# Cross stage of a decoder block: the score banks as two tensors of two banks, two maxima of eight heads per tile in place of four of four heads

## The chip, the core and the metric

The kernel runs on one core of one Trainium2 chip. TensorE (PE in the profile; PEld are its weight loads), VectorE (DVE), ScalarE (ACT), GpSimd (POOL) and SyncE (SP, which issues DMAs here) each run their own queue in order and wait for one another through semaphores. The metric is the device time of one execution in microseconds (us); the median of three runs before the change is 1945.37 us (1944.71 to 1945.51).

## The reference

```python
x = x + _L0_attn_ref(_layernorm(x, axis=-1), ...)                    # causal attention over the first axis
x = x + _L0_xattn_ref(_layernorm(x, axis=-1), ctx_1024, ctx_1024, mask_BxS2_bf1, ...)
x = x + _L0_ffn_ref(_layernorm(x, axis=-1), ...)
return x

def _L0_xattn_ref(q, k, v, attention_mask, Wq, bq, Wk, bk, Wv, bv, Wo, bo):   # N_HEADS = 16, HEAD_DIM = 32
    ...
    scores = jnp.einsum('bnlh,bnph->bnlp', qm, km) / np.sqrt(HEAD_DIM).astype(np.float32)
    mask = attention_mask[:, None, None, :]
    scores = jnp.where(mask, scores, MASK_FILL)
    attn = jax.nn.softmax(scores, axis=-1)
    out = jnp.einsum('bnlp,bnph->bnlh', attn, vm)
    ...
    return out @ Wo.T + bo
```

x is 4 x 2048 x 512 in fp32, the context of the cross attention 4 x 128 x 512. The softmax of the cross attention runs over 128 context positions for each of 16 heads.

## The kernel before

The first stage (`first_block`, up to about 900 us of the span) computes the self attention and writes its result to a scratch tensor in DRAM. The change does not touch it. The second stage (`cross_block`) computes the cross attention and the feed-forward part. It walks over 16 steps j = 0 to 15 of 512 tokens (with a lead-in step -1 and two trailing steps 16 and 17), and each step over four tiles t = 0 to 3 of 128 tokens. `run_steps` writes out steps -1 to 2 and 15 to 17 one by one and runs steps 3 to 14 in a hardware loop of six passes with two steps each. In the written-out steps the counts of the semaphore waits are constants; in the loop they are register values, and a queue then holds small register instructions (named L55 in the profile) between the others.

The order on each engine is the order in which the code is written; nothing reorders it. All stages of a tile are pipelined over several tiles: while one tile's scores are computed, the output projection of the tile before, the norm and transposes of earlier tiles and the feed-forward part of the step before go on between them.

For one tile t the cross attention goes as follows.

1. PE writes the scores of 16 heads x 128 positions into the four PSUM banks `sc` (L1234 puts the mask in, L1242 adds 48 products). The last four of the 48 matmuls finish one bank each and raise `scored` by one each.
2. DVE takes the negated maximum of each head from the banks (`tops(g)`, L1419): four TENSOR_REDUCE of 512 elements per partition, each for the 4 heads of one bank, each raising `topped`. Between `tops(0)` and `tops(1)` stands BN_STATS (L1426) of an earlier tile's x2, between `tops(1)` and `tops(2)` its BN_AGGR (L1431) and variance `vare` (L1433).
3. ACT takes the exponential (L1346): 16 ACTIVATE per tile, one per head, with the row sum through the accumulator. Before each group g of four it waits for `topped` to have reached that group.
4. PE transposes the 16 heads' probabilities (L1309) in four groups into the four `ring` banks, ACT (L1319) and DVE (L1386) take each group out as a high and a low half. Before the next tile's scores PE waits until all four groups of exponentials are done.

After its four maxima DVE has, in this order: `out` (L1440, the feed-forward result, which frees a `ring` bank), the normalisation of the previous tile's attention (L1447, L1451), for t = 0 and 1 the statistics `stats_c` of the next step (L1457), for t = 1 and 2 the low halves of two transposes `xT_c` (L1386), the residual (L1476), `x2T` and `aT_c` (L1386), and the four `pT` (L1386). POOL waits for `vare`, takes its power -0.5 (L1169) and makes `xn2` in two passes (L1171, L1175, printed as `xn`), which PE transposes (L1219) into `x2T`. The `ring` banks go round by a fixed table (`TURNS`): for t = 1 and 2 the bank of the output projection `wo` (L1214) is the one that `out` used, so PE waits there for DVE L1440; the third transposed group of probabilities (L1309) uses the bank of `x2T`, so PE waits there for DVE's `x2T`.

Of the kernel before, what the change touches and what calls it, by code (L numbers as in the profile page):

```python
# [21 lines left out]
F32 = mybir.dt.float32  # L22
# [7 lines left out]
P = 128  # L30
# [6 lines left out]
C = 128  # L37
# [13 lines left out]
def wait(eng, sem, count):  # L51

    if isinstance(count, int) and count <= 0:
        return
    eng.wait_ge(sem, count)  # L55
# [41 lines left out]
def has(j, shift=0):  # L97

    return not isinstance(j, int) or 0 <= j + shift < TILES
# [900 lines left out]
def head_of(slot):  # L1000

    return 4 * (slot % 4) + slot // 4
# [17 lines left out]
def cross_block(nc, x1_dram, scratch, w_in, b_in, out, keep):  # L1020

    with ExitStack() as stack:
        def sb(name, shape, dt=F32):
            return stack.enter_context(nc.sbuf_tensor(name, shape, dt))

        def sem(name):
            return stack.enter_context(nc.semaphore(name))
# [9 lines left out]
        ones = sb("ones", [P, P], F32R)  # L1037
# [19 lines left out]
        ntop = sb("ntop", [P, H])  # L1057
# [5 lines left out]
        stats2, mv2, vare2, rstd2 = (sb(f"{n}_2", sh) for n, sh in  # L1063
                                     (("stats", [P, 6]), ("mv", [P, 2]), ("vare", [P, 1]), ("rstd", [P, 1])))

        sc = [stack.enter_context(nc.psum_tensor(f"sc{m}", [P, 512], F32)) for m in range(4)]
        ring = [stack.enter_context(nc.psum_tensor(f"ring{i}", [P, 512], F32)) for i in range(4)]

        psum = {k: sem(f"psum_{k}") for k in TURNS_OVER}
# [10 lines left out]
        scored, topped, exped, summed = sem("scored"), sem("topped"), sem("exped"), sem("summed")  # L1080
# [121 lines left out]
        def _(pe):  # L1202
# [19 lines left out]
            def step(j, p):  # L1222
                for t in range(R):
                    cols = slice(t * P, (t + 1) * P)
                    if has(j):

                        if t == 0:
                            wait(pe, taken["q"], 4 * (j + 1))
                            wait(pe, k_in, 32 * (j + 1))

                        wait(pe, exped, 16 * j + 4 * t)
                        for i in range(4):
                            part = slice(DH * i, DH * (i + 1))
                            nc.tensor.matmul(sc[i][:, :], ones[part, :],  # L1234
                                             fill[part, :].rearrange("p (o c) -> p o c", o=1).to_broadcast([DH, 4, C]),
                                             start=True, stop=False)
                        for n, (a, b) in enumerate(PASSES):
                            for m in range(DK):
                                for i in range(4):
                                    part = slice(DH * i, DH * (i + 1))  # L1240
                                    done = n == 2 and m == DK - 1
                                    last = nc.tensor.matmul(sc[i][:, m * C:(m + 1) * C], q[a][part, m, cols],  # L1242
                                                            kt[part, b, m, :], start=False, stop=done)
                                    if done:
                                        last.then_inc(scored, 1)
# [33 lines left out]
                    if t == 3 and active(j, "s", 0):  # L1279

                        wait(pe, taken["x2T"], 4 * j)
                        for i in range(2):
                            dst = bank(j, p, ("s", i))
                            part = slice(2 * P * i, 2 * P * (i + 1))
# [31 lines left out]
        def _(act):  # L1316
# [4 lines left out]
            def step(j, p):  # L1321
# [10 lines left out]
                for t in range(R):  # L1332
                    for g in range(4):
                        if g == 3 and t in (1, 2) and has(j, 1):
                            for i in (2 * t - 2, 2 * t - 1):
                                if i == 0:
                                    wait(act, psum["q"], 4 * (j + 1))
                                take_hi(j, p, "xT", i, xT[0][:, :, i * P:(i + 1) * P])
                        if has(j):

                            wait(act, topped, 16 * j + 4 * t + g + 1)
                            wait(act, psum["pT"], 16 * j + 4 * t - 3 + g)
                            if g == 0:
                                wait(act, taken["pv"], 4 * j + t - 1)
                            for h in range(4 * g, 4 * g + 4):
                                last = nc.scalar.activation(prob[:, h, :], sc[g][:, (h % 4) * C:(h % 4 + 1) * C],  # L1346
                                                            ACT.Exp, bias=ntop[:, h:h + 1],
                                                            accum_out=total[:, t % 2, head_of(h):head_of(h) + 1])
                            last.then_inc(exped, 1)
# [31 lines left out]
        def _(dve):  # L1381
# [6 lines left out]
            def step(j, p):  # L1388
# [17 lines left out]
                for t in range(R):  # L1406
                    two, one = active(j, "x2T", t), has(j, 1) and t < 2
                    part = slice(2 * t, 2 * t + 2)
# [3 lines left out]
                    def tops(g):  # L1412

                        if not has(j):
                            return
                        wait(dve, scored, 16 * j + 4 * t + g + 1)
                        if g == 0:
                            wait(dve, exped, 16 * j + 4 * t)
                        nc.vector.tensor_reduce(ntop[:, 4 * g:4 * g + 4], sc[g][:, :].rearrange("p (h c) -> p h c", c=C),  # L1419
                                                AX.X, ALU.max, negate=True).then_inc(topped, 1)  # L1420


# [7 lines left out]
                    if two:  # L1430
                        nc.vector.bn_aggr(mv2[:, :], stats2[:, :]).then_inc(mv2_done, 1)  # L1431
                        wait(dve, mv2_done, over2)
                        nc.vector.tensor_scalar(vare2[:, :], mv2[:, 1:2], EPS, None, ALU.add).then_inc(var2_done, 1)  # L1433
                    tops(2)
                    tops(3)
                    if active(j, "out", t):
                        wait(dve, psum["out"], TURNS_OVER["out"](j, t))
                        if t == 0:
# [146 lines left out]
```

## Time and profile before

| | |
|---|---|
| median of 3 runs | 1945.37 us |
| profiled execution, time | 1944.82 us |
| profiled execution, span | 1943.0 us |
| PE busy | 1721.7 us (89%) |
| DVE busy | 1565.6 us (81%) |
| ACT busy | 1000.7 us (52%) |
| POOL busy | 1018.2 us (52%) |
| DVE L1419, the maxima | 256 instructions, 170.2 us |
| ACT L1346, the exponentials | 1024 instructions, 362.3 us |

The span is what the trace covers; the execution's own time is 1.8 us longer. Busy shares are means over the two stages and over steps with different limits. The chain that ended last is, in shares of the span, 30% PE, 14% DVE, 6% issue and 3% ACT. In the timeline a bracket behind a row gives the idle time of the engine before it and what ended it. Rows of the timeline merge equal neighbours (x2, x4), and a row of DVE or ACT can begin a little before the one ahead of it has ended, since the engines overlap the end of one instruction with the start of the next.

### The profile page before, as it was taken

The numbers are of one execution on the slowest core, as the hardware profiler recorded it, in microseconds if no ns is written. First come the engines' busy times: TensorE is split into PE (matmuls) and PEld (weight loads), VectorE is DVE, ScalarE is ACT, GpSimd is POOL, SyncE is SP. The second block draws the span as 40 slices with busy tenths as digits, with TensorE's granted clock in tenths as the row PEclk, the third lists the DMA queues.
The fourth block names the chain that finished last, engine by engine and source line by source line (L and its number), as shares of the span: only waits on it lengthen the run. The fifth ranks groups of instructions, "written<-read, shape, count | busy, mean of one in ns | idle before, by whom it ended". The sixth has DMA issues, their size and how long they took to land.

```text
span 1943.0 us, 39562 instructions
## 1 busy us (share of the span) xinstructions
PE 1721.7 (89%) x14022; PEld 1422.4 (73%) x14022; DVE 1565.6 (81%) x2287; ACT 1000.7 (52%) x3134; POOL 1018.2 (52%) x739
## 2 busy tenths in 40 slices
PE   5799999999999999936899898988988889989975
PEld 4578888888888888724777777776777777767764
DVE  5598888888888888773688887887887878878874
ACT  3332232223322223113677776776777767767771
POOL 3466666666666666654356543563446434644422
PEclk8899999999999999966999998998998989989997
DMA  5401111111111110031111011110111111101101
GB/s 174 136 1 44 44 44 44 44 47 54 49 43 43 43 44 22 23 119 51 41 41 63 18 57 58 58 50 26 57 58 40 42 53 57 63 19 57 35 18 44
DMA packets 55796, 98.30 MB, mean 51 GB/s; under 512 B 5296, under 2 KB 13616, under 8 KB 55600
## 3 DMA queue, kind: packets, MB, share of 16 engines
q1 hardware_dynamic: 53728, 94.12, 14.4%
q8 instruction: 112, 1.84, 0.4%
q10 hardware_dynamic: 1872, 1.66, 0.3%
q14 instruction: 84, 0.69, 0.1%
HBM read 58.80 MB, written 36.96 MB: 49 GB/s over the span
## 4 chain that ended last, share of the span: by engine, by line
PE 30%; DVE 14%; issue 6%; ACT 3%; POOL 1%; DVEq 1%; POOLq 0%; ACTq 0%
PE ring L1214 19%; PE sc L1242 4%; PE ring L1309 3%; DVE ntop L1419 3%; ACT prob_c L1346 2%; DVE stats_c L1457 2%; DVE x2T L1386 2%; PE ring L1267 1%; PE sc L1234 1%; DVE stats L1426 1%; PE ring L1219 1%; DVE x L1440 1%; DVE pT L1386 1%; DVE x L1476 1%; ACT x2T L1319 1%
## 5 line engine op out<-in xcount | busy, mean ns | idle before, releaser
L401 PE MATMUL qb<-wqkv,xT 128*128 128x512 f32 x2304 | 553.1, 394 | 4.9 <-DVE wqkv L825 4.9
L401 PEld LDWEIGHTS qb<-wqkv,xT 128*128 128x128 f32 x2304 | 430.2, 189 | 94.0 <-DVE wqkv L825 5.1
L1346 ACT ACTIVATE prob_c<-sc,ntop 128x128 f32<-128x128 f32 x1024 | 362.3, 392 | 155.0 <-DVE ntop L1419 155.0
L1169 POOL TENSOR_TENSOR rstd<-vare,half_c 128x1 f32<-128x1 f32 x64 | 35.2, 549 | 467.5 <-DVE vare L1433 467.5
L1214 PE MATMUL ring<-wqkv,aT_c 128*128 128x512 f32 x768 | 201.9, 414 | 39.7 <-DVE x L1440 39.7
L1346 ACT ACTIVATION_READ_ACCUMULATOR prob_c<-sc,ntop 128x1 f32 x1024 | 237.1, 232 | 0.0
L312 POOL TENSOR_TENSOR prod_pool<-v,prob 128x1024 f32<-128x1024 f32 x64 | 174.9, 2732 | 85.5 <-DVE prob L751 79.8
L582 ACT ACTIVATE qk<-qb 128x512 f32<-128x512 f32 x128 | 76.3, 596 | 269.6 <-PE qb L401 269.6
L1419 DVE TENSOR_REDUCE ntop<-sc 128x4 f32<-128x512 f32 x256 | 170.2, 688 | 51.2 <-PE sc L1242 37.7
L490 PE MATMUL ob<-wout,aT 128*128 128x512 f32 x768 | 192.2, 400 | 10.7 <-DVE aT L781 10.7
L1214 PEld LDWEIGHTS ring<-wqkv,aT_c 128*128 128x128 f32 x768 | 145.5, 196 | 75.8 <-DVE x L1440 36.0
L1214 PE MATMUL ring<-xT_c,wqkv 128*128 128x512 f32 x768 | 185.4, 400 | 1.4 <-DVE xT_c L1386 1.4
L1309 PE MATMUL ring<-ident,prob_c 128*128 128x128 f32 x1024 | 148.5, 281 | 27.8 <-DVE x2T L1386 13.7
L582 ACT ACTIVATE v<-qb 128x512 f32<-128x512 f32 x64 | 38.3, 599 | 260.2 <-PE qb L401 255.5
L490 PEld LDWEIGHTS ob<-wout,aT 128*128 128x128 f32 x768 | 142.2, 190 | 39.6 <-DVE aT L781 11.1
L1214 PEld LDWEIGHTS ring<-xT_c,wqkv 128*128 128x128 f32 x768 | 144.6, 190 | 36.0 <-DVE xT_c L1386 1.8
L1386 DVE TENSOR_TENSOR pT<-ring,pT 128x512 f16<-128x512 f32 x256 | 158.7, 681 | 3.4 <-ACT pT L1319 3.3
L1309 PEld LDWEIGHTS ring<-ident,prob_c 128*128 128x128 f32 x1024 | 114.5, 143 | 56.0 <-issue 41.7
L1319 ACT ACTIVATE pT<-ring 128x512 f16<-128x512 f32 x256 | 146.1, 608 | 11.7 <-PE ring L1309 7.3
L687 DVE TENSOR_TENSOR prod<-qk 128x512 f32<-128x512 f32 (+1 forms) x64 | 136.6, 2135 | 0.3
L353 POOL TENSOR_TENSOR xres<-x_tile,bout 128x512 f32<-128x512 f32 x64 | 120.1, 1907 | 2.4 <-POOL attn L322 2.0
L1242 PEld LDWEIGHTS sc<-kt,q 32*128 32x128 f32 x3072 | 105.0, 199 | 13.9 <-issue 11.6
(139 smaller groups left out, 3228.4 us busy)
## 6 DMA issues: line engine op xcount, KB each, us to landing
x_tile<-in_x SPq DMA_DIRECT2D x16, 1024.0 KB, 5.4
x_scratch<-xres SPq DMA_DIRECT2D x16, 1024.0 KB, 4.3
x_tile<-x_scratch SPq DMA_DIRECT2D x16, 1024.0 KB, 7.7
out<-x SPq DMA_DIRECT2D x64, 256.0 KB, 2.0
kt<-k_scratch SPq DMA_DIRECT2D x16, 512.0 KB, 3.3
v_c<-v_scratch SPq DMA_DIRECT2D x16, 256.0 KB, 3.9
raw<-in_wqkv SPq DMA_DIRECT2D x3, 1024.0 KB, 6.9
k_scratch<-xT SPq DMA_DIRECT2D x8, 256.0 KB, 5.5
```

The source lines that it names most:

```text
L312: nc.gpsimd.tensor_tensor(prod_pool[:, :, :].rearrange("p s (h d) -> p (s h) d", d=DH), v[:, s:s + 2, :].rearrange("p s (h d) -> p (s h) d ...
L353: last = nc.gpsimd.tensor_tensor(xres[p][:, t, :], x[p][:, t, :], bout[:, :], ALU.add)
L401: last = nc.tensor.matmul(qb[g % 4][:, :], xT[p][a][:, k, t * P:(t + 1) * P], wqkv[b][:, k, c * D:(c + 1) * D], start=(n == 0), stop=(n == ...
L490: last = nc.tensor.matmul(ob[t % 2][:, :], aT[t % 2][a][:, k, :], wout[b][:, k, :], start=(n == 0), stop=(n == 11))
L687: nc.vector.tensor_tensor(prod[:, 0:n, :], qk[:, 1, 0:n, :], qk[:, 0, t:t + 1, :].to_broadcast([P, n, D]), ALU.mult).then_inc(qk_mul, 1)
L1214: last = nc.tensor.matmul(dst, s, m, start=(n == 0), stop=(n == len(terms) - 1))
L1242: last = nc.tensor.matmul(sc[i][:, m * C:(m + 1) * C], q[a][part, m, cols], kt[part, b, m, :], start=False, stop=done)
L1309: last = nc.tensor.transpose(dst[:, h * P:(h + 1) * P], prob[:, 4 * g + h, :], ident[:, :])
L1319: nc.scalar.activation(dst, ring[bank_of(p, (kind, i))][:, :], func, **kw).then_inc(hi[kind], 1)
L1346: last = nc.scalar.activation(prob[:, h, :], sc[g][:, (h % 4) * C:(h % 4 + 1) * C], ACT.Exp, bias=ntop[:, h:h + 1], accum_out=total[:, t % ...
L1386: nc.vector.tensor_tensor(dst, src, hi_part, ALU.subtract).then_inc(taken[kind], 1)
L1419: nc.vector.tensor_reduce(ntop[:, 4 * g:4 * g + 4], sc[g][:, :].rearrange("p (h c) -> p h c", c=C), AX.X, ALU.max, negate=True).then_inc(t ...
```

## The change

The four one-bank tensors become two tensors of two banks each (`sc_pair`); `sc[i]` are views of the same four banks, so PE and ACT address what they did. DVE's `tops` is called twice per tile instead of four times: `tops(0)` reads the first pair of banks (8 heads, 1024 elements per partition) and waits for the second bank to be scored, `tops(1)` reads the second pair and waits for the fourth. `topped` now rises twice per tile, and ACT waits for one rise before groups 0 and 1 and for two before groups 2 and 3. `tops(2)` and `tops(3)`, which stood between `vare` and `out`, are gone.

```diff
-        sc = [stack.enter_context(nc.psum_tensor(f"sc{m}", [P, 512], F32)) for m in range(4)]
+        sc_pair = [stack.enter_context(nc.psum_tensor(f"sc{m}", [P, 2, 512], F32)) for m in range(2)]
+        sc = [sc_pair[m // 2][:, m % 2, :] for m in range(4)]
...
-                            nc.tensor.matmul(sc[i][:, :], ones[part, :],
+                            nc.tensor.matmul(sc[i], ones[part, :],
...
-                            wait(act, topped, 16 * j + 4 * t + g + 1)
+                            wait(act, topped, 8 * j + 2 * t + g // 2 + 1)
...
-                        wait(dve, scored, 16 * j + 4 * t + g + 1)
+                        wait(dve, scored, 16 * j + 4 * t + 2 * g + 2)
                         if g == 0:
                             wait(dve, exped, 16 * j + 4 * t)
-                        nc.vector.tensor_reduce(ntop[:, 4 * g:4 * g + 4], sc[g][:, :].rearrange("p (h c) -> p h c", c=C),
+                        nc.vector.tensor_reduce(ntop[:, 8 * g:8 * g + 8],
+                                                sc_pair[g][:, :, :].rearrange("p b (h c) -> p (b h) c", c=C),
                                                 AX.X, ALU.max, negate=True).then_inc(topped, 1)
...
                         nc.vector.tensor_scalar(vare2[:, :], mv2[:, 1:2], EPS, None, ALU.add).then_inc(var2_done, 1)
-                    tops(2)
-                    tops(3)
```

DVE in the loop, tile t = 1 from its maxima to `out`. Before:

```order
L1419 TENSOR_REDUCE ntop<-sc 128x4 [waits exped,scored]
L1426 BN_STATS stats<-x_0 128x6 [waits taken_wo]
L55 REGISTER_ALU [waits c_xn2,c_bn2]
L1419 TENSOR_REDUCE ntop<-sc 128x4 [waits scored]
L1431 BN_AGGR mv<-stats 128x2
L1433 TENSOR_SCALAR vare<-mv 128x1 [waits c_mv2]
L55 REGISTER_ALU
L1419 TENSOR_REDUCE ntop<-sc 128x4 [waits scored]
L55 REGISTER_ALU
L1419 TENSOR_REDUCE ntop<-sc 128x4 [waits scored]
L55 REGISTER_ALU
L1440 TENSOR_TENSOR x_1<-ring,x_1 128x512 [waits psum_out]
```

The same place of the changed kernel (its line numbers are one or two higher):

```order
L1420 TENSOR_REDUCE ntop<-sc 128x8 [waits exped,scored]
L1428 BN_STATS stats<-x_0 128x6 [waits taken_wo]
L55 REGISTER_ALU [waits c_xn2,c_bn2]
L1420 TENSOR_REDUCE ntop<-sc 128x8 [waits scored]
L1433 BN_AGGR mv<-stats 128x2
L1435 TENSOR_SCALAR vare<-mv 128x1 [waits c_mv2]
L55 REGISTER_ALU
L1440 TENSOR_TENSOR x_1<-ring,x_1 128x512 [waits psum_out]
```

All the maxima now stand ahead of `vare`; before, half of them stood behind it. `out` follows `vare` directly.

ACT in the loop, from `x2T` to the next tile's exponentials. Before:

```order
L1319 ACTIVATE x2T<-ring 128x4x128 [waits psum_x2T]
L1319 ACTIVATE aT_c<-ring 128x512 [waits psum_aT,psum_wo]
L1319 ACTIVATE pT<-ring 128x512 [waits psum_pT,psum_pv]
L1319 ACTIVATE pT<-ring 128x512 [waits psum_pT] x3
L55 REGISTER_ALU
L1346 ACTIVATE prob_c,total_c<-sc,ntop 128x128 [waits taken_pv,psum_pT,topped]
```

After:

```order
L1320 ACTIVATE x2T<-ring 128x4x128 [waits psum_x2T]
L1320 ACTIVATE aT_c<-ring 128x512 [waits psum_aT,psum_wo]
L55 REGISTER_ALU [waits psum_pv]
L1320 ACTIVATE pT<-ring 128x512 [waits psum_pT]
L55 REGISTER_ALU
L1320 ACTIVATE pT<-ring 128x512 [waits psum_pT]
L55 REGISTER_ALU
L1320 ACTIVATE pT<-ring 128x512 [waits psum_pT]
L55 REGISTER_ALU
L1320 ACTIVATE pT<-ring 128x512 [waits psum_pT]
L55 REGISTER_ALU
L1347 ACTIVATE prob_c,total_c<-sc,ntop 128x128 [waits taken_pv,psum_pT,topped]
```

In the loop the counts of `topped` and of the other semaphores no longer share registers in the same way, so register instructions now stand between the four `pT` of ACT; DVE gets one per two `pT` as well. Between groups of exponentials ACT has fewer of them than before. PE's order is the same instruction for instruction.

## Rows read from the trace of the kernel before

**Rows 1.** Waits, 900 to 1900 us: who waited for whom: total, times, longest.

```profile
POOL rstd L1169 <- DVE vare L1433: 457.7, 48, 27.4
ACT prob_c L1346 <- DVE ntop L1419: 155.0, 64, 8.8
```

**Rows 2.** Groups of DVE, shapes kept apart: count, busy us, mean ns, idle before.

```profile
L1419 DVE TENSOR_REDUCE ntop<-sc 128x4 f32<-128x512 f32 x256 | 170.2, 688 | 51.2 <-PE sc L1242 37.7 <-DVE stats L1426 2.5
...
L696 DVE TENSOR_REDUCE logit<-prod 128x32 f32<-128x1024 f32 x16 | 19.3, 1208 | 0.0
```

**Rows 3.** Timeline of DVE in the first stage: start, duration in us.

```profile
514.64 1.22 DVE L687 TENSOR_TENSOR prod<-qk 128x1024 f32<-128x1024 f32 x1
515.77 0.69 DVE L792 TENSOR_TENSOR xT<-tb,xT 128x512 fp32r<-128x512 f32 x1
```

**Rows 4.** Timeline of a looped step, tile t = 1.

```profile
1347.43 0.69 DVE L1419 TENSOR_REDUCE ntop<-sc 128x4 f32<-128x512 f32 x1
...
1348.15 0.37 ACT L1346 ACTIVATE prob_c<-sc,ntop 128x128 f32<-128x128 f32 x1 [1.84 <-DVE ntop L1419]
...
1349.65 0.15 DVE L1433 TENSOR_SCALAR vare<-mv 128x1 f32<-128x1 f32 x1
1349.75 1.29 DVE L1419 TENSOR_REDUCE ntop<-sc 128x4 f32<-128x512 f32 x2
...
1350.96 0.68 DVE L1440 TENSOR_TENSOR x<-ring,x 128x512 f32<-128x512 f32 x1
...
1351.51 1.04 POOL L1175 TENSOR_TENSOR xn<-xn,rstd 128x512 f32<-128x512 f32 x1
...
1351.69 3.05 PE L1214 MATMUL ring<-wqkv,aT_c 128*128 128x512 f32 x12 [1.27 <-DVE x L1440]
...
1354.31 0.44 ACT L1346 ACTIVATE prob_c<-sc,ntop 128x128 f32<-128x128 f32 x1
...
1355.21 0.60 ACT L1319 ACTIVATE x2T<-ring 128x512 fp32r<-128x512 f32 x1 [0.37 <-PE ring L1219]
...
1355.99 0.68 DVE L1386 TENSOR_TENSOR x2T<-ring,x2T 128x512 fp32r<-128x512 f32 x1
```

**Rows 5.** Timeline of the same step, tile t = 2.

```profile
1366.68 0.45 ACT L1346 ACTIVATE prob_c<-sc,ntop 128x128 f32<-128x128 f32 x1
...
1367.57 0.60 ACT L1319 ACTIVATE x2T<-ring 128x512 fp32r<-128x512 f32 x1 [0.36 <-PE ring L1219]
...
1368.20 0.69 DVE L1386 TENSOR_TENSOR x2T<-ring,x2T 128x512 fp32r<-128x512 f32 x1 [0.38 <-ACT x2T L1319]
```

**Rows 6.** Timeline of a looped step, tile t = 3: the row after a long idle.

```profile
1380.22 0.60 ACT L1319 ACTIVATE x2T<-ring 128x512 fp32r<-128x512 f32 x1 [1.77 <-PE ring L1219]
```

**Rows 7.** Timeline of the next looped step, tile t = 0.

```profile
1400.37 1.04 POOL L1175 TENSOR_TENSOR xn<-xn,rstd 128x512 f32<-128x512 f32 x1
...
1401.46 0.42 PEld L1219 LDWEIGHTS ring<-ident,xn 128*128 128x128 f32 x4 [0.53 <-POOL xn L1175]
...
1402.62 0.66 ACT L1319 ACTIVATE x2T<-ring 128x512 fp32r<-128x512 f32 x1
...
1403.81 0.69 DVE L1386 TENSOR_TENSOR x2T<-ring,x2T 128x512 fp32r<-128x512 f32 x1
```

**Rows 8.** The chain that ended last, steps 0 and 1 and step 15: start, length.

```profile
908.49 5.71 ACT prob_c L1346 x32
...
946.54 1.05 POOL xn L1175
947.64 1.09 PE ring L1219 x8
...
967.03 3.38 ACT prob_c L1346 x19
...
1842.17 3.38 ACT prob_c L1346 x19
```

**Rows 9.** Timeline of step 15, tile t = 1: matmuls after an idle time.

```profile
1854.12 4.58 PE L1214 MATMUL ring<-wqkv,aT_c 128*128 128x512 f32 x12 [2.16 <-DVE x L1440]
```

## The prediction

> **What bounds the kernel now.** I read the waits first. All 64 tiles begin with ACT idle until DVE has its first maximum [rows 1]: the exponentials start as soon as the first four heads are reduced, and ACT then has 16 of them to do. So the length of the first reduce is a delay for ACT, whatever DVE saves later. The same view shows POOL waiting for `vare`, 458 us in 48 waits: two changes of the order touch an engine that waits right there. Whether such a delay reaches the end is a matter of each tile, so next I followed the timeline of single tiles.
>
> Tile 1 of a looped step is a DVE tile [rows 4]. DVE starts its maxima at 1347.43 and works almost without a gap to `x2T` at 1355.99. PE stands 1.27 us before `wo`, because its bank is freed by DVE's `out`. ACT gets to `x2T` with time to spare: its last exponential starts at 1354.31, exponentials follow each other every 0.34 us, so ACT is free at 1354.65, and it takes `x2T` at 1355.21 when PE has it. That is 0.56 us of slack (the row's bracket says 0.37, since it counts from the end of the accumulator read, which overlaps).
>
> Tile 2 is close to it, but DVE waits for ACT's `x2T` there, and ACT for PE [rows 5]. Slack of ACT by the same reckoning: 1367.57 - (1366.68 + 0.34) = 0.55 us. Tile 3 is PE's: it ends in 48 matmuls of q, and ACT has stood idle 1.77 us before its `x2T` [rows 6]. In tile 0 PE's transpose of `xn` starts right after POOL is done, 1400.37 + 1.04 = 1401.41 against 1401.46 [rows 7], after its weight load stood 0.53 us: POOL just now binds there. DVE takes `x2T` at 1403.81, 0.59 us after ACT's has ended (1402.62 + 0.60), behind its own statistics. ACT is exactly full: it takes `x2T` 0.34 us after its last exponential.
>
> The written-out steps differ. In steps 0 and 1 `out` is still missing on DVE, and the chain runs through ACT's exponentials [rows 8]: 32 of its instructions in the first tile, and it goes on so in tiles 1 and 2 of step 0 and tiles 0, 1 and 2 of step 1; tile 0 of step 15 is of the same kind. In tile 3 of step 0 the chain runs through POOL's `xn` into PE.
>
> **The change part by part.** *The reduce.* 512 elements take 688 ns, 1024 elements in the first stage 1208 ns [rows 2]. That one reads SBUF and these read PSUM, but both are fp32 with runs of equal work per element. I take 1.21 us, so the first maximum is ready 0.52 us later, plus 0.03 us since DVE waits for the second bank. ACT starts 0.55 us later in every tile. The bounds of a reduce over two banks: not under twice the elements' time (2 x 0.6 = 1.2 less a start), and at most two separate ones, 1.38.
>
> *DVE's saving.* Neighbours overlap: two reduces take 1.29 us, so one start to the next is 0.60 [rows 4]. After a 1024 element instruction the next starts 1.13 us later (515.77 - 514.64) [rows 3]. Per pair 2 x 0.60 - 1.13 = 0.07, per tile 0.13 us, and 0.03 of it is lost at the start; `out` comes 0.10 us earlier. From 1350.96 it moves to about 1350.86. The register and wait instructions between `vare` and what follows are no longer under a running reduce: in tiles 1 and 2 one stands there in both kernels and the step from `vare` is 0.10 us as before; in tile 0 there are two, which I put at 0.05 to 0.1 us.
> The Trainium skill (VectorE: DVE Perf Modes, section on the TRN2 errata) gives a PSUM operation 120 cycles on top of one per element, at 0.96 GHz, which would make four reduces into two a saving of 0.25 us per tile. By it the sum would be lower by about 0.12 us in every tile in which DVE binds. The row disagrees: start to start is 0.60, so most of the fixed part is overlapped, and I go by the rows.
>
> *`vare` and POOL.* Ahead of `vare` there were two reduces and are now two long ones: 2 x 0.53 = 1.06 us later, so POOL's `xn` too. In tile 1 POOL is done at 1351.51 + 1.04 = 1352.55 and PE needs it only after `wo`, at 1351.69 + 3.05 = 1354.74 [rows 4]: 2.2 us of cover for 1.06. I take tiles 2 and 3 as covered alike. In tile 0 of the loop PE's transpose moves from 1401.46 to about 1402.53 and ACT's `x2T` to 0.64 later, 1403.17. ACT's own exponentials now end at 1402.62 + 0.53 = 1403.15. Both come out together, DVE could take it at 1403.80, against 1403.81 before: the 0.59 us that DVE's statistics had cover both delays, and nothing is left over. With the two register instructions I charge 0.03 per tile 0.
>
> *The sum, by place.*
> - Step 0, tiles 0 to 2, ACT on the chain: 3 x 0.55 = 1.65.
> - Step 0, tile 3, POOL on the chain: 1.06.
> - Step 1, tiles 0 to 2, ACT on the chain: 1.65. Tile 3, PE's: 0.
> - Step 2: as in the loop, but the DVE queue is shorter there and covers less: 0.3, between 0 and 0.55 x 3.
> - Loop, 12 steps. Tile 0: +0.03. Tile 1: the saving stands as long as ACT keeps up; ACT is free at 1354.65 + 0.55 = 1355.20, just before 1355.21: -0.09. Tile 2: 0.55 of delay against 0.55 of slack, +0.01. Tile 3: 0. Together -0.05 x 12 = -0.6.
> - Step 15: tile 0 ACT +0.53, tiles 1 and 2 DVE's `out` binds, 2 x -0.1: +0.3.
> - Longer idle times of PE in step 0 tile 3 and step 1 tile 0 (each 1.06 us longer, since PE waits for POOL there). After an idle of 2.16 us twelve matmuls took 4.58 us [rows 9] where they take 3.05 at full clock [rows 4], so this costs between 0 and 1.53 each; I put 0.6 for both.
>
> Sum: 1.65 + 1.06 + 1.65 + 0.3 - 0.6 + 0.3 + 0.6 = +5.0 us. On the profiled execution's 1944.82 that is 1949.8; the median of the runs stands 0.55 above it, so 1950.4. What can be told from no change here is about 0.2%, 3.9 us; the sum lies just above it.
>
> The unknowns: each tile of the loop is balanced to 0.05 us between three engines, and 0.1 us in 36 tiles is 3.6 us. The error isn't even: later arrivals cost in full, earlier ones are cut off by the next engine. ACT's new register instructions between the four `pT` cost between 0 and about 0.05 each; DVE takes `pT` at 0.60 us per group and ACT is ahead by half a microsecond, so I count 0.
>
> **The rivals.**
>
> *A, forecast.* As summed: 1950.4, on its own 1947.5 to 1953.
>
> *B, the slack isn't there.* Tiles 1 and 2 in the loop have 0.55 us of slack for 0.55 of delay. If the two-bank reduce is 0.1 to 0.2 us longer (up to 1.38), or the takes of `xT_c` slip, every excess shows in 36 tiles: 0.15 x 36 = 5.4 us more, 1955.8. In full, with no cover at all, 0.55 x 36 = 20 us, 1970. For it speaks how narrow the fit is; against it that both reduces are known to the ns.
>
> *C, not slower: DVE's order decides all through.* Place: `out` in tiles 0 to 2, on which PE and then DVE itself depend. If each tile gains the saving in full and ACT's and POOL's delays are covered in the loop, it is -0.10 x 36 = -3.6 us against +5.0 us in the written-out steps: 1944.82 + 1.4 + 0.55 = 1946.8. If the overlap of neighbours doesn't hold for such reduces, four at 688 ns against two at 1208 save 0.34 us, less 0.03 at the start: -0.31 x 36 = -11, and 1939.4. It turns to not slower from 0.14 us per tile in the loop on, and to faster than the 3.9 us from 0.25. For it speaks that DVE has next to no gap in tile 1; against it that in tiles 0 and 2 `x2T` comes from ACT, which is later. That the change does less than it says belongs here: 128 instructions go, but the elements stay.
>
> *D, PE's clock.* A longer idle in tile 0 of each looped step (by 1.06 us, on top of up to 0.53) lets the clock fall from the 2.4 GHz to the 1.2 GHz level, so the 48 score matmuls behind it take longer: by half the 3.0 of a `wo`, 1.5 us, in 12 steps, 18 us: 1968. Against it: an idle of 1.27 us before `wo` in tile 1 does not do it, its twelve matmuls run in 3.05 [rows 4]; the tile 0 idle would lie between that and the 2.16 us of [rows 9].
> The Trainium skill (TensorE: Matmul & The Clock Gate, section What's actually happening) says that the throttled state is the default and activity releases it, so that any lost activity brings the fall nearer. [rows 4] against [rows 9] agree in kind; by it D would be likelier than I make it.
>
> **How the numbers follow.** A 0.52, B 0.18, C 0.25, D 0.05. Of A about two thirds lie above 3.9 us, so slower gets 0.35 + 0.18 + 0.05 = 0.58. Same gets A's other 0.17 and most of C, 0.15: 0.32. Faster is the rest of C, 0.10. The range leaves out D and the far part of B above, the fast part of C below: 1945.2 to 1957.
>
> **What will show it.** In the changed profile: DVE L1420 at 1.20 to 1.23 us (a longer one makes B); ACT's first exponential about 0.55 us further behind the scores in each tile; in tile 1 of the loop DVE `x2T` released by DVE and ACT together, its bracket near zero; in tile 2 ACT's idle before `x2T` gone; PE's transpose of `xn` in tile 0 waiting about 1 us for POOL; the step length in the loop within 0.1 us of before, and steps 0 and 1 about 4.4 us longer together. The forecast is wrong if the loop's tiles move by more than 0.1 us each, to either side.

## The result and the profile after

| | before | after |
|---|---|---|
| median of the runs | 1945.2 us (6 runs, 1940.89 to 1946.66) | 1953.45 us (6 runs, 1951.69 to 1954.35) |
| profiled execution: time, span | 1944.82, 1943.0 us | 1952.6, 1950.8 us |
| busy DVE, ACT | 1565.6, 1000.7 us | 1560.9, 995.6 us |

The ratio is 1.0044, with an interval of 1.0031 to 1.0057: 8.25 us more by the medians. DVE is busy for 4.7 us less in the changed kernel, and the kernel is slower.

The groups and the waits after, in the form of [rows 1, 2]. Groups: instruction, count | busy us, mean ns | idle before and who ended it. Waits: who waited for whom: total, times, longest. The last line is of the kernel before, for the wait of ACT ahead of `x2T`.

```profile
L1420 DVE TENSOR_REDUCE ntop<-sc 128x8 f32<-128x1024 f32 x128 | 156.3, 1223 | 53.5 <-PE sc L1243 46.1 <-DVE stats L1428 2.5
```

```profile
POOL rstd L1170 <- DVE vare L1435: 481.1, 61, 27.8
ACT prob_c L1347 <- DVE ntop L1420: 190.9, 64, 9.9
...
ACT x2T L1320 <- PE ring L1220: 22.1, 17, 2.2
```

```profile
ACT x2T L1319 <- PE ring L1219: 42.9, 46, 2.9
```

The long reduce takes 1.223 us, inside the 1.20 to 1.23 of the prediction. ACT's wait for its first maximum grew from 155.0 to 190.9 us, 35.9 / 64 = 0.56 us per tile. ACT waited for PE ahead of `x2T` 46 times before and 17 times after: in 29 tiles the late start has used up what ACT had to spare. Neither wait alone says anything of the end. So the timeline of the same loop step again, tile t = 1, as [rows 4]; the scores of this tile (the first mask matmul, from PE's timeline) start at 1353.28 here and at 1345.61 before, so 7.67 us is to be taken off each time.

```profile
1355.13 1.23 DVE L1420 TENSOR_REDUCE ntop<-sc 128x8 f32<-128x1024 f32 x1 [0.17 <-PE sc L1243]
...
1356.39 0.37 ACT L1347 ACTIVATE prob_c<-sc,ntop 128x128 f32<-128x128 f32 x1 [2.41 <-DVE ntop L1420]
...
1358.53 0.69 DVE L1440 TENSOR_TENSOR x<-ring,x 128x512 f32<-128x512 f32 x1
...
1359.27 3.03 PE L1215 MATMUL ring<-wqkv,aT_c 128*128 128x512 f32 x12 [1.17 <-DVE x L1440]
...
1360.28 1.04 POOL L1176 TENSOR_TENSOR xn<-xn,rstd 128x512 f32<-128x512 f32 x1
...
1362.49 0.47 ACT L1347 ACTIVATE prob_c<-sc,ntop 128x128 f32<-128x128 f32 x1
...
1362.84 0.70 ACT L1320 ACTIVATE x2T<-ring 128x512 fp32r<-128x512 f32 x1
...
1363.57 0.69 DVE L1387 TENSOR_TENSOR x2T<-ring,x2T 128x512 fp32r<-128x512 f32 x1
```

`out` stands at 1358.53 - 7.67 = 1350.86, 0.10 earlier, and PE's bracket before `wo` is shorter by the same 0.10. POOL's `xn` is 1.10 later (1352.61 against 1351.51), and nobody waits for it. ACT's first exponential is 0.57 later. ACT takes `x2T` with no idle at all, 0.35 after its last exponential, and DVE's `x2T` is 0.09 earlier than before. The slack is used up, and the tile is 0.08 us shorter.

Tiles t = 2 and t = 3 of that step, as [rows 5, 6]:

```profile
1374.77 0.48 ACT L1347 ACTIVATE prob_c<-sc,ntop 128x128 f32<-128x128 f32 x1
...
1375.12 0.72 ACT L1320 ACTIVATE x2T<-ring 128x512 fp32r<-128x512 f32 x1
...
1375.86 0.69 DVE L1387 TENSOR_TENSOR x2T<-ring,x2T 128x512 fp32r<-128x512 f32 x1 [0.49 <-ACT x2T L1320]
...
1387.89 0.60 ACT L1320 ACTIVATE x2T<-ring 128x512 fp32r<-128x512 f32 x1 [1.24 <-PE ring L1220]
```

In tile 2 (scores at 1365.57, before 1357.98: 7.59 off) ACT starts `x2T` 0.04 us earlier than before but shows 0.72 us for it in place of 0.60. The same row of ACT shows 0.70 in tile 1 above, where it too stands right behind the last exponential's accumulator read, and 0.60 in tile 3 below, where ACT is idle before it. DVE is 0.07 later. The start-to-start spacing of 0.34 us had hidden that 0.12. In tile 3 the idle fell from 1.77 to 1.24 us, which is cover used and nothing lost.

The next step's tile t = 0, as [rows 7] (scores at 1401.65, before 1393.98: 7.67 off):

```profile
1409.09 1.04 POOL L1176 TENSOR_TENSOR xn<-xn,rstd 128x512 f32<-128x512 f32 x1
...
1410.18 0.66 PE L1220 MATMUL ring<-ident,xn 128*128 128x128 f32 x4 [1.16 <-POOL xn L1176]
...
1410.88 0.60 ACT L1320 ACTIVATE x2T<-ring 128x512 fp32r<-128x512 f32 x1
...
1411.51 0.69 DVE L1387 TENSOR_TENSOR x2T<-ring,x2T 128x512 fp32r<-128x512 f32 x1
```

POOL is 1.05 later, PE stands 1.16 us for it, and DVE's `x2T` is 0.03 later. The whole delay went into DVE's statistics, as the prediction had it.

The changed kernel's chain through step 0 tile 3, as [rows 8]: start, length, what.

```profile
949.11 0.17 DVE vare L1435
...
949.34 0.56 POOL rstd L1170
949.90 1.02 POOL xn L1172
...
950.99 1.05 POOL xn L1176
...
952.08 1.10 PE ring L1220 x8
```

So far every step is as forecast, but for the 0.12 us in tile 2. To see where the time went I laid the starts of the mask matmuls (L1235, one group per tile) of both traces beside each other. The table gives each tile's length in the kernel before and, behind it, by how much it is longer after the change, all in us, worked out from the timeline of PE. The loop's row gives the middle one of the twelve steps; its sum is that of all 48 tiles.

| | tile 0 | tile 1 | tile 2 | tile 3 | sum | forecast |
|---|---|---|---|---|---|---|
| step 0 | 9.34 +0.55 | 14.20 +0.21 | 11.22 +1.47 | 21.45 +1.33 | +3.56 | +2.71 |
| step 1 | 10.77 +1.70 | 11.74 +0.57 | 11.73 +0.56 | 23.10 -0.09 | +2.74 | +1.65 |
| step 2 | 11.34 +0.33 | 12.16 +0.13 | 12.14 +0.15 | 23.88 -0.09 | +0.52 | +0.3 |
| loop, 12 steps, each | 11.81 +0.04 | 12.37 -0.08 | 12.22 +0.07 | 23.79 0 | -0.45 in all | -0.6 |
| step 15 | 11.15 +0.53 | 13.72 -0.09 | 13.73 -0.09 | | +0.35 | +0.3 |

The loop's sum needs care. Ten of its tiles touch the branch back (tile 3 of steps 4, 6, 8, 10 and 12 and the tile 0 behind each), and they vary by up to 0.7 us either way: here they make up -0.67 together. The other 38 tiles, in which the change can be read, come to +0.22, where the forecast had -0.6. That -0.45 lies so close to -0.6 is chance. The sum of all tiles is 6.72. A further 0.88 lies ahead of the first tile, where the programs are alike; in the kernels below that term is anything between -0.32 and +2.43, so it can't be put down to the change. 0.2 lies behind the last. 6.72 + 0.88 + 0.2 = 7.8, the difference of the spans.

The excess over the forecast is in step 0 tile 2 and step 1 tile 0, and the stretches of the trace around PE's transposes there say why. First the kernel before, then after (stretch, length, busy us of each engine with its count, granted clock, DMA):

```profile
938.30:941.70 3.40, 3.29 (x49) 2.65 (x48) 2.91 (x5) 3.04 (x9) 0.00 (x0) 1.00 0.02 5
970.90:974.30 3.40, 2.70 (x54) 2.18 (x56) 3.37 (x6) 2.65 (x5) 3.24 (x4) 1.00 0.02 5
```

```profile
940.70:944.10 3.40, 3.40 (x20) 2.89 (x22) 2.63 (x5) 2.56 (x7) 0.00 (x0) 0.54 0.02 5
974.90:978.30 3.40, 3.40 (x19) 3.40 (x18) 2.82 (x4) 2.63 (x8) 3.13 (x4) 0.53 0.00 0
```

The granted clock is 1.00 (2.4 GHz) before and 0.53 (1.2 GHz for nearly all of it) after. PE's own rows, before and after:

```profile
937.77 0.63 PE L1219 MATMUL ring<-ident,attn_c 128*128 128x128 f32 x4 [1.43 <-DVE xT_c L1386]
938.37 2.40 PE L1309 MATMUL ring<-ident,prob_c 128*128 128x128 f32 x16
...
969.09 0.66 PE L1219 MATMUL ring<-ident,xn 128*128 128x128 f32 x4 [0.97 <-POOL xn L1175]
...
970.02 1.04 PE L1309 MATMUL ring<-ident,prob_c 128*128 128x128 f32 x8
971.76 1.23 PE L1309 MATMUL ring<-ident,prob_c 128*128 128x128 f32 x8 [0.70 <-DVE x2T L1386]
```

```profile
939.89 0.63 PE L1220 MATMUL ring<-ident,attn_c 128*128 128x128 f32 x4 [1.98 <-DVE xT_c L1387]
940.49 3.39 PE L1310 MATMUL ring<-ident,prob_c 128*128 128x128 f32 x16
...
974.62 0.73 PE L1220 MATMUL ring<-ident,xn 128*128 128x128 f32 x4 [2.06 <-POOL xn L1176]
...
976.00 3.13 PE L1310 MATMUL ring<-ident,prob_c 128*128 128x128 f32 x16
```

The idle ahead grew from 1.43 to 1.98 us in the one place and from 0.97 to 2.06 in the other. Behind it, in the first place, the same 16 transposes take 3.39 us in place of 2.40. In the second they took 1.04 and 1.23 us before, with a wait of 0.70 between them, and take 3.13 in one piece after: the slower transposes fill the wait for `x2T` and more. The Trainium skill (TensorE: Matmul & The Clock Gate, section What's actually happening) calls the throttled state the default that activity has to hold off; the two stretches agree.

### The profile page after: what moved, and what is told of

It is laid out like the page before. It is cut to its first block, busy times and chain, and to the rows that moved or that the text cites. A ratio compares the mean times of both kernels' runs of the same rounds, so it can differ in the third digit from the quotient of the medians.

```text
span 1950.8 us, 39458 instructions
## 1 busy us (share of the span) xinstructions
PE 1724.3 (88%) x14022; PEld 1425.5 (73%) x14022; DVE 1560.9 (80%) x2159; ACT 995.6 (51%) x3134; POOL 1018.1 (52%) x739
## 4 chain that ended last, share of the span: by engine, by line
PE 28%; DVE 12%; ACT 8%; issue 6%; POOL 1%; DVEq 0%; POOLq 0%; ACTq 0%
PE ring L1215 16%; ACT prob_c L1347 5%; PE sc L1243 4%; PE ring L1310 3%; DVE ntop L1420 3%; DVE x2T L1387 2%; DVE stats_c L1457 2%; PE sc L1235 1%; PE ring L1268 1%; PE ring L1220 1%; DVE pT L1387 1%; DVE stats L1428 1%; ACT xT_c L1320 1%; DVE x L1476 1%; ACT x2T L1320 1%
## 5 line engine op out<-in xcount | busy, mean ns | idle before, releaser
L1347 ACT ACTIVATE prob_c<-sc,ntop 128x128 f32<-128x128 f32 x1024 | 361.4, 404 | 190.9 <-DVE ntop L1420 190.9
L1347 ACT ACTIVATION_READ_ACCUMULATOR prob_c<-sc,ntop 128x1 f32 x1024 | 250.3, 244 | 0.0
L1420 DVE TENSOR_REDUCE ntop<-sc 128x8 f32<-128x1024 f32 x128 | 156.3, 1223 | 53.5 <-PE sc L1243 46.1
```

Source lines behind the costliest of these rows:

```text
L1420: nc.vector.tensor_reduce(ntop[:, 8 * g:8 * g + 8], sc_pair[g][:, :, :].rearrange("p b (h c) -> p (b h) c", c=C), AX.X, ALU.max, negate=Tr ...
```

## Experiments

All comparisons are with the kernel before, run on the same chip. Per-tile figures are differences to its profiled trace, as in the table.

**1. ACT's delay alone.** Before, with four short reduces, but both of a pair are done before ACT may start; `vare` stays where it was in time, which takes a tiny instruction in place of the reduce.

```diff
-                            wait(act, topped, 16 * j + 4 * t + g + 1)
+                            wait(act, topped, 16 * j + 4 * t + 2 * (g // 2) + 2)
...
+                    tops(1)
                     (BN_STATS)
-                    tops(1)
+                    nc.vector.tensor_scalar(pad[:, :], b2[:, 0:1], EPS, None, ALU.add)
```

> Four reduces of four heads as before, but both of the first pair ahead of BN_STATS, and ACT waits for them in pairs; a one-element DVE operation between BN_STATS and BN_AGGR (about 0.1 us) is added. ACT then starts 0.60 us later, vare moves by only 0.1 us. Theory (ACT's start and POOL's vare are two separate costs): against before, tiles 0 to 2 of step 0 and of step 1 +0.6 us each, tile 3 of step 0 only +0.1 (it was +1.3 in the change), loop tiles 0 to 2 about +0.1 each from the added operation; step 15 tile 0 +0.6; in all +8 us, and 1 to 2 more where PE's clock falls. Rival (vare's delay alone made the change slower): steps 0 and 1 stay as before, only the added operation shows, +4 us.

Measured: 1952.2 us (4 runs), ratio 1.0044 [1.0027, 1.0061]. Step 0: +0.59, +0.12, +1.49, +0.24; step 1: +0.57, +0.58, +0.58, 0; step 2: +0.38, +0.16, +0.18; loop +0.06, -0.02, +0.10; step 15 +0.57, +0.06, +0.08. Tiles 0 to 2 are as in the changed kernel, the 1.33 of step 0 tile 3 is down to 0.24, and step 1 tile 0 is at 0.57 in place of 1.70. The granted clock at its step 0 tile 2 is 0.51. So ACT's late start gives the 0.55 per tile and the clock fall in step 0 tile 2; the rest of tile 3 and the fall in step 1 tile 0 are not its doing. That `vare` alone was the cause is refuted. The total by runs is not smaller than that of the changed kernel: it has the small extra instruction on DVE (loop tiles 0, 1 and 2 are 0.02 to 0.06 longer than in the changed kernel, 1.2 us over the 38 tiles away from the branch), and its trace is 7.3 us longer over the tiles; intervals of 2.5 to 3.5 us either way can't tell the two totals apart. What separates the causes is the tiles, not the totals.

**2. `vare` early, the rest as changed.** The changed kernel with the second long reduce behind `vare`.

```diff
-                    tops(1)
+                    nc.vector.tensor_scalar(pad[:, :], b2[:, 0:1], EPS, None, ALU.add)
                     (BN_AGGR, vare)
+                    tops(1)
```

> The changed kernel with BN_AGGR and vare ahead of the second long reduce, and a one-element DVE operation (0.1 us) ahead of BN_AGGR. vare comes 1.0 us earlier than in the change, ACT starts as late as there. Theory: against the change, tile 3 of step 0 -1.0 to -1.2 us, tile 0 of step 1 about -1.1 (the longer idle of PE and the fall of its clock behind it go), tile 0 of step 2 -0.3, loop tile 0 -0.05, tile 1 +0.05: -2.5 us in all, so about +6 against before. Rival (ACT's start alone counts): 0 to +2 against the change.

Measured: 1951.3 us (5 runs), ratio 1.0043 [1.0029, 1.0057]; by the medians 7.9 us above before. Step 0: +0.56, +0.18, +1.47, +0.27; step 1: +0.54, +0.56, +0.55, 0; step 2: +0.31, +0.14, +0.15; loop +0.20, -0.08, +0.06. 1.33 - 0.27 = 1.06 is POOL's term in step 0 tile 3, as forecast. The second place of the low clock is gone as well:

```profile
940.70:944.10 3.40, 3.40 (x20) 2.89 (x22) 2.63 (x5) 2.55 (x7) 0.00 (x0) 0.53 0.02 5
974.90:978.30 3.40, 2.60 (x56) 2.25 (x56) 3.40 (x6) 2.58 (x5) 3.24 (x4) 1.00 0.02 5
```

So the later `vare` costs 1.06 + 1.16 us in the written-out steps. One thing I had wrong: loop tile 0 was to become shorter by a few hundredths and became 0.20 longer. DVE waits 0.65 us before its residual there in place of 0.29; what it waits for I did not find, and over 12 tiles that gives most of the 2.2 us back: against before the total is 7.9 us where about 6 were forecast.

**3. The first maximum short again.** Banks 0 and 1 one by one, banks 2 and 3 in one reduce of eight heads behind `vare`.

```diff
-                            wait(act, topped, 16 * j + 4 * t + g + 1)
+                            wait(act, topped, 12 * j + 3 * t + min(g, 2) + 1)
...
-                        wait(dve, scored, 16 * j + 4 * t + g + 1)
+                        wait(dve, scored, 16 * j + 4 * t + (1, 2, 4)[g])
...
+                        src = (sc[g].rearrange("p (h c) -> p h c", c=C) if g < 2 else
+                               sc_pair[1][:, :, :].rearrange("p b (h c) -> p (b h) c", c=C))
...
-                    tops(3)
```

> Three reduces: banks 0 and 1 one by one as before, banks 2 and 3 in one long reduce behind vare. ACT's start and vare are where they were before the change, DVE saves one start, 0.07 us. Theory: steps 0 and 1 as before within 0.1 us, tiles 0 to 2 of steps 2 to 15 -0.03 to -0.07 each: -1 to -3 us against before. Rival (the register instructions that the other counts put into ACT's and DVE's queues cost time in the loop): loop tiles at or above before, 0 to +3 us.

Measured: 1942.17 us (10 runs) against 1943.43 (14 runs), ratio 0.9990 [0.9980, 0.9999]. Steps 0 and 1 are as before within 0.07; in the loop, away from the branch, every tile 0 to 2 is 0.05 to 0.08 shorter. That is the saving of one merged pair, 0.07 by [rows 3, 4], now kept in all three tiles, since neither ACT nor POOL is later. The total, 1.3 us lower, lies inside the forecast of 1 to 3 but is barely clear of no change; the tiles are the stronger evidence. The loss of the change hangs on where the long reduces stand: the first one delays ACT, and the two of them ahead of `vare` delay POOL.

One more tile differs in this trace: step 15 tile 1 is 1.63 us shorter than before. It is so in run 2 too (-1.61), and in the kernel of runs 6 to 9 that differs from the one before only behind the loop (-1.56). This is the place of [rows 9], and the same 12 matmuls behind the same idle time run at either level there. The row of the last-named kernel, against 4.58 us before:

```profile
1855.04 3.01 PE L1214 MATMUL ring<-wqkv,aT_c 128*128 128x512 f32 x12 [2.16 <-DVE x L1447]
```

So an idle of about 2 us is followed by the low clock in some traces and not in others, and a fall seen in one trace alone is no proof of a cause. The fall in step 0 tile 2 stands on more: the 16 transposes there take 3.4 to 3.6 us in all five kernels in which ACT starts late and this idle time is not filled, and 2.4 us in all five in which ACT starts as before (run 5, which fills it, is the eleventh).

**4. ACT one reduce later still.** Before, with ACT waiting for two maxima at the start of the exponentials.

```diff
-                            wait(act, topped, 16 * j + 4 * t + g + 1)
+                            wait(act, topped, 16 * j + 4 * t + max(g, 1) + 1)
```

> The kernel before with one change: ACT waits for the second maximum before its first exponential, which is 1.41 us later where BN_STATS stands between, 0.60 where not. Theory (slack of ACT in the loop 0.55 to 0.6 us, the rest in full): loop tile 0 +0.8, tile 1 +0.7 to 0.85, tile 2 +0.85, tile 3 0; step 0 +0.6 per tile 0 to 2; step 1 +1.4 each in tiles 0 to 2; in all about +39 us and some more for PE's clock. Rival (no slack at all): +1.4 in each of 36 loop tiles, +60 us or more.

Measured: 1997.01 us (2 runs), ratio 1.0275 [1.0253, 1.0296]. Here ACT starts behind the second short reduce, which has the statistics ahead of it, 1.40 us later than before. Loop tiles: +0.97, +0.78, +0.93, tile 3 0. Tile 1 of the same step:

```profile
1377.23 0.37 ACT L1346 ACTIVATE prob_c<-sc,ntop 128x128 f32<-128x128 f32 x1 [3.25 <-DVE ntop L1419]
...
1383.35 0.47 ACT L1346 ACTIVATE prob_c<-sc,ntop 128x128 f32<-128x128 f32 x1
...
1383.69 0.71 ACT L1319 ACTIVATE x2T<-ring 128x512 fp32r<-128x512 f32 x1
```

Of the 1.40 us of delay 0.43, 0.62 and 0.47 do not come out in tiles 0, 1 and 2; the rest does. The loop's slack is real and is of the size that the prediction gave it; the changed kernel, with 0.55, stands on its edge. The total came out at +53.6 us in place of the 39 plus clock: in the tile 1s where the clock falls it is 1.5 to 2.2 us in place of 0.78, tile 0 was under-estimated (0.97 and up to 1.7 for 0.8), and tiles 1 and 2 of step 1 came out at 2.15 and 2.05 for 1.4.

**5. PE kept busy.** The changed kernel with six matmuls of 512 columns in each of three idle times of PE (step 0 tiles 2 and 3, step 1 tile 0); they write a bank that is overwritten right after, so the output is the same.

```diff
+            def keep_busy(dst):
+                for _ in range(6):
+                    nc.tensor.matmul(dst[:, :], wq[0][:, 0, 0:P], wq[0][:, 0, :], start=True, stop=True)
...
+                        if is_step(j, 0) and t == 3 or is_step(j, 1) and t == 0:
+                            keep_busy(dst)
...
+                        if is_step(j, 0) and t == 2:
+                            wait(pe, taken["pv"], 2)
+                            keep_busy(ring[1])
```

> The changed kernel with six extra 512-column matmuls, overwritten afterwards, in each of three idle times of PE: before the transpose of attn in step 0 tile 2, before the transpose of xn in step 0 tile 3 and in step 1 tile 0. They fit into the idle time. Theory (two falls of the granted clock, behind step 0 tile 2 and behind step 1 tile 0, are part of the change's cost): both stretches stay at full clock, step 0 tile 2 at +0.6 instead of +1.5 against before, step 0 tile 3 at +1.1 instead of +1.3, step 1 tile 0 at +0.6 instead of +1.7: -2 us against the change. Rival (the falls don't hang on these idle times): tiles as in the change or slower by the extra matmuls.

Measured: 1939.23 us (6 runs) against 1945.57, ratio 0.9960 [0.9947, 0.9972]. In the tiles it did what it should: step 0 +0.56, +0.24, +0.47, +1.09, step 1 +0.58, +0.55, +0.55. The clock is 1.00 in both stretches:

```profile
939.00:946.00 7.00, 6.29 (x81) 4.87 (x79) 4.89 (x8) 6.02 (x22) 0.60 (x1) 1.00 0.00 0
974.00:982.00 8.00, 7.09 (x133) 6.15 (x132) 7.62 (x13) 5.53 (x19) 6.98 (x7) 1.00 0.01 2
```

So the low clock is worth 1.00 + 0.24 + 1.12 = 2.4 us. But the kernel is 6 us faster than before and, by the two differences to before, 14 to 15 faster than the changed one, where 2 were forecast. The tiles name the place: tile 0 of steps 5, 7, 9, 11 and 13, the first behind the loop's branch, is 1.7 to 3.1 us shorter, 11.2 us in all; everything else in the loop is as in the changed kernel.

**6 to 9. Where the loop stands in PE's code.** The waits of the kernel before have two stops at the branch, both put down to "issue", five times each:

```profile
PE sc L1234 <- issue: 17.9, 5, 3.7
...
PE sc L1242 <- issue: 9.7, 5, 2.1
```

and its timeline at one branch shows the second one inside the score matmuls, behind the first of them:

```profile
1330.53 0.80 PE L1234 MATMUL sc<-fillrows,ones 32*128 32x512 f32 x4 [3.62 <-issue]
1331.11 0.31 PE L1242 MATMUL sc<-kt,q 32*128 32x128 f32 x1
1333.32 1.98 PE L1242 MATMUL sc<-kt,q 32*128 32x128 f32 x33 [1.90 <-issue]
```

In run 5 the second is missing. Its extra matmuls stand ahead of the loop and do nothing in it, so I tried the position alone: 18 matmuls of 128 columns (overwritten too), in the lead-in step ahead of the loop, in three kernels, and once behind the loop.

```diff
+            def keep_busy(dst, count):
+                for _ in range(count):
+                    nc.tensor.matmul(dst[:, 0:P], wq[0][:, 0, 0:P], wq[0][:, 0, 0:P], start=True, stop=True)
...
+                    if is_step(j, -1) and t == 1:
+                        keep_busy(ring[bank_of(p, ("xT", 0))], 18)
```

Before, with the 18 ahead of the loop:

> The kernel before with 18 extra 128-column matmuls (overwritten) on PE in the lead-in step, ahead of the loop, in a wait of PE of about 10 us. The last run was 14 us faster than the change although only 2.4 us of it came from the three padded idle times; its loop's first tiles (every second step) were 2 to 3 us shorter, and a stop of about 2 us inside the score matmuls was gone. Theory (the place of the loop in PE's code decides whether that second stop occurs, whatever the reduces do): the same here, five first tiles -2 us each and more, in all -8 to -12 us against before, all other tiles as before. Rival (the gain came from PE's clock or from the padded places themselves): no change within 1 us.

Measured: 1932.53 us (4 runs) against 1946.1 (18 runs), ratio 0.9928 [0.9911, 0.9946], 13.6 us less for the 8 to 12 forecast. All tiles as before but the five behind the branch, at -2.04, -3.30, -3.15, -2.28, -2.37 (and, by -0.5 to +0.2, the tile 3 ahead of each). The same branch as above:

```profile
1329.16 0.51 PE L1238 MATMUL sc<-fillrows,ones 32*128 32x512 f32 x4 [3.26 <-issue]
1329.49 1.81 PE L1246 MATMUL sc<-kt,q 32*128 32x128 f32 x48
```

One stop is left, and so it is in all five passages. (The four mask matmuls take 0.51 us here in place of 0.80, but that is this passage: they take 0.80 in three of the five of this kernel, and in four of the five before.) The clock falls here too, but for a shorter time: the granted clock is down in the first stretches of the score matmuls and back at 1.00 from 1334 on, 4.8 us behind the start of the mask matmuls.

```profile
1330.10:1332.00 1.90, 1.90 (x34) 1.69 (x31) 0.69 (x2) 0.00 (x0) 0.00 (x0) 0.59 0.02 4
1332.00:1334.00 2.00, 2.00 (x51) 1.48 (x50) 1.76 (x5) 1.81 (x11) 0.15 (x1) 0.53 0.02 4
1334.00:1336.00 2.00, 2.00 (x16) 1.66 (x13) 1.97 (x5) 2.00 (x13) 1.92 (x3) 1.00 0.00 0
```

In the kernel before it is at 0.50 from the mask matmuls on, and 6.8 us behind them still:

```profile
1337.30:1339.30 2.00, 2.00 (x50) 1.78 (x50) 1.78 (x5) 2.00 (x13) 0.77 (x2) 0.50 0.01 4
```

The profile's pages show one more difference. They list a DMA queue q8 of the kind "instruction", with its packets, megabytes and share; before, then with the 18 matmuls:

```profile
q8 instruction: 112, 1.84, 0.4%
```

```profile
q8 instruction: 107, 1.75, 0.4%
```

Five packets fewer, of about 16 KB each, for five passages without the second stop. It holds for all eleven kernels: 112 in the seven that have the stop, 107 in the four that don't.

Run 3's kernel with the same 18:

> Three reduces (two short, one long) and the 18 matmuls in the lead-in together. Theory: both add up: -2.5 us from the loop's tiles and -8 to -12 from the second stop, -10 to -14 against before, the fastest version so far. Rival: the loop's place moves the two differently, only -2.

Measured: 1929.31 us (4 runs), ratio 0.9916 [0.9898, 0.9933], 16.8 us less for the 10 to 14 forecast. It is the fastest kernel here; the two gains add up in the tiles (-13.8 us behind the branch, -1.9 in the rest of the loop).

Before, with the 18 in step 16 behind the loop:

> The kernel before with the same 18 matmuls put into step 16, behind the loop. Theory (the place of the loop in the code counts, not the number of instructions): loop as before, the second stop stays, total within 2 us of before (the matmuls stand on a path at the end and may cost up to 2 us). Rival (the length of the code counts): the stop goes as with the matmuls ahead of the loop.

Measured: 1946.22 us (10 runs), ratio 1.0003 [0.9993, 1.0013]; the second stop is there, five times, 9.9 us in all. So neither the 18 matmuls as such nor the length of the program removes the stop; what stands ahead of the loop does.

The changed kernel with the 18 ahead of the loop:

> The changed kernel with the 18 matmuls in the lead-in only. Theory: the second stop goes (-8 to -12 us), the two falls of PE's clock in steps 0 and 1 stay (+2.4 us against the run with the matmuls in the three idle times): step 0 tile 2 +1.5, step 1 tile 0 +1.7 against before; -2 to +0 us against before in all, and 8 us above the kernel before that has the same 18 matmuls. Rival: those falls go too.

Measured: 1942.02 us (10 runs), ratio 0.9976 [0.9966, 0.9986]. That is 4.1 us below before, for the 0 to 2 forecast. Against run 6, on the same chip, it is 9.5 us more: the cost of the change, 8.25 before, is the same here as far as the two intervals, 2 and 3.4 us either way, can tell. The two stretches of low clock stay (step 0 tile 2 +1.61, step 1 tile 0 +1.70), as they should.

## Why the prediction was right

The forecast was 1950.4 us, slower; measured were 1953.45, inside the range and on the same side.

- *The reduce and ACT's late start.* Forecast 1.21 and 0.55 us, measured 1.22 and 0.56. Shown to be the cause by run 1 (the delay alone makes the same tiles slower) and run 3 (without it they are not).
- *The loop's slack.* Forecast +0.03, -0.09, +0.01 per step, measured +0.04, -0.08, +0.07. Away from the branch that is +0.22 in all where the sum had -0.6; the -0.45 over all its tiles is nearer to the forecast only by the scatter at the branch. Rival B (the slack isn't there) did not come. It was closer than it looked. In tile 2 ACT's `x2T` lasts 0.12 us longer behind an accumulator read, which the spacing of the exponentials doesn't show. That is why the term of tile 2 was too low. Run 4 shows the edge.
- *POOL.* 1.06 us in step 0 tile 3: shown by run 2, 1.33 against 0.27. In loop tile 0 covered by DVE's statistics, as said.
- *Rival C (DVE's order decides).* It was right for what DVE saves, 0.08 in tile 1 with both pairs merged and 0.07 in each tile in run 3, and wrong in that ACT takes it back in tiles 0 and 2. Its sum also starts too low: it sets the loop against +5.0 us in the written-out steps, but 5.0 has the loop's -0.6 in it already, so they are 5.6, and the rival's times would be 0.6 us higher.
- *Rival D (the clock).* Not in the loop: after the 1.16 us idle of tile 0 PE's rows are as fast as before.
- *The mis-sized term: PE's clock in the written-out steps.* The last item of the sum put 0.6 us for two places. It was 1.9 net: 0.92 in step 0 tile 2 (1.47 less the 0.55 of the delay; 1.00 by run 5), 0.24 in tile 3, 1.12 in step 1 tile 0, less about 0.35 in step 0 tile 1, where the clock was down in both kernels and rose earlier within the tile after the change (the 16 transposes take 3.28 us there, 3.62 before; run 3's kernel with the 18 matmuls shows -0.38 in this tile too, so it may be chance). Run 5 takes the first three away. Of the two places named one was right (step 1 tile 0, idle 2.06 us); step 0 tile 2 was not on the list, since there it is ACT's delay and not POOL's that lengthens the idle, to 1.98. I had asked only where `vare` is late. The sign named for steps 0 and 1, about 4.4 us longer together, failed by this: they are 6.30 longer. With 1.9 for 0.6 the sum would be 6.3, and the tiles show 6.72; the loop's term is 0.15 of the rest and step 2, 0.52 for 0.3, another 0.2.
- The rest of the 8.25 us, some 1.5, lies within what start and tail of the program vary by between kernels; I do not ascribe it. So the forecast's 5.0 was right in where the time goes and in its sign, and low by 1.7 us of the 6.7 that the tiles show.

## What to carry to other kernels

Merging instructions on the busiest engine saves only what does not overlap (0.07 us per pair here), while the first result comes later by a whole instruction; so merge the last ones and keep the first short, and ask of each consumer how much slack it has in tiles with cover and in those without, at the start and the end of the pipeline. Where the longest idle times of PE grow by half a microsecond or more, look at the granted clock behind them, for every cause that lengthens them. A single trace can show either clock level at such a place, so compare the place over several kernels. And read "issue" stops at a hardware loop's branch as a cost of its own: here the second one, 13 us, was larger than the change under study.

## What the runs showed that I had not expected

- At the hardware loop's branch PE stands still for 3.4 to 3.7 us before (3.2 to 3.9 over the traces), and a second stop of 1.6 to 2.1 us inside the matmuls behind it comes or goes with 18 matmuls ahead of the loop: 13.1 us in the tiles over five passages, 13.6 by the medians. Of these 9.7 are the idle time of the stop itself; that the rest is the longer stretch of low clock behind it is read from one passage only. The second stop goes with one more packet on the "instruction" queue q8 per passage, 112 against 107. That PE waits for this packet is argued from this count, not shown: no trace ties the two together in time. Which numbers of instructions ahead of the loop bring the stop and which don't was not tried.
- PE idle times of 1.98 and 2.06 us were followed by transposes at the 1.2 GHz level, ones of 1.43 and 0.97 us at the same places were not. In run 2 the step 0 tile 2 place falls as well and the other, with `vare` early, does not. Yet an idle of 2.16 us in step 15 was followed by the low level before (4.58 us for 12 matmuls) and by the high one in another kernel (3.01), so the length of the idle alone does not settle it.
- A 1024 element reduce from PSUM takes 1.223 us against 1.208 for the same one from SBUF in the first stage.
